# Causal attention: q and k split in their projected layout with stacks built by DMA, and the attention output normalised in place of the probabilities

## The diff under test

q and k are projected two heads at a time, and the high and low parts are now written in that layout, `hi` by ScalarE and `lo` by VectorE, both straight from the PSUM bank; the copy `raw` and the half-width operations are gone. Eight DMAs per pair of heads build the stacks `qks` and `ksw` from `hi` and `lo`. The next projection waits for `lo_ready` where it waited for `kept`. The probabilities stay unnormalised: the reciprocals of the sums are widened by GpSimd to 64 columns per head, transposed by TensorE behind the value products, copied by ScalarE to `scale`, and VectorE multiplies the output by `scale` when it takes it from PSUM. The slots of VectorE's work for the next pair move. Blank lines and the lists of semaphores are left out of the diff.

```diff
@@ -914,8 +914,8 @@
     ACT_SLOTS = (0, 3, 5, 6, 8, 9)
-    HIGH_SLOTS = (2, 4, 6, 8)
-    DVE_SLOTS = {0: 2, 1: 4, 2: 8, 3: 9, 6: 10, 7: 14}
+    DVE_SLOTS = {0: 1, 1: 4, 2: 6, 3: 7, 6: 10, 7: 14}
+    STACKS = 8
     def big(j):
@@ -925,19 +925,21 @@
-        qs = sb("qs", [P, 2, 2, S], F32R); ks = sb("ks", [P, 2, 2, S], F32R)
-        raw = sb("raw", [P, 2, 512])
+        qks = sb("qks", [P, 2, 2, 2, S], F32R)
         ksw = sb("ksw", [P, 2, 2, S], F32R)
+        hi = sb("hi", [P, 2, S], F32R); lo = sb("lo", [P, 2, S], F32R)
         v = sb("v", [P, 2, TB, P])
-        smin = sb("smin1", [P, UN]); sums = sb("sums1", [P, UN]); recip = sb("recip1", [P, UN])
+        smin = sb("smin1", [P, UN]); sums = sb("sums1", [P, TB, 2]); recip = sb("recip1", [P, TB, 2])
+        scale = sb("scale1", [P, 2 * P])
+        wide = sb("wide1", [P, TP, 2, 2, D1]); ones = sb("ones1", [P, 2, 2, D1])
         prob = [sb("prob_long", [P, 2, S]), sb("prob_short", [P, 2, HB * P])]
@@ -966,24 +968,44 @@
         def _(sp):
-            def swap(u):
+            def stack(u):
                 for h in range(2):
-                    sp.dma_start(ksw[h * D1:(h + 1) * D1, u].bitcast(F32), ks[(1 - h) * D1:(2 - h) * D1, u].bitcast(F32)).then_inc(swapped, 16)
-            sp.wait_ge(lo_ready, 2)
-            swap(0)
-            def step(it, u):
-                sp.wait_ge(lo_ready, 4 * it + 6)
-                swap(1 - u)
+                    mine, top, low = slice(h * D1, (h + 1) * D1), slice(0, D1), slice(D1, 2 * D1)
+                    sp.dma_start(qks[top, u, :, h, :].bitcast(F32), hi[mine].bitcast(F32)).then_inc(stacked, 16)
+                    sp.dma_start(qks[low, u, :, h, :].bitcast(F32), lo[mine].bitcast(F32)).then_inc(stacked, 16)
+                    sp.dma_start(ksw[top, u, h, :].bitcast(F32), lo[mine, 0].bitcast(F32)).then_inc(stacked, 16)
+                    sp.dma_start(ksw[low, u, h, :].bitcast(F32), hi[mine, 0].bitcast(F32)).then_inc(stacked, 16)
+            sp.wait_ge(lo_ready, 4)
+            stack(0)
+            def step(it, u):
+                sp.wait_ge(lo_ready, 4 * it + 8)
+                stack(1 - u)
             steps(sp, N, step)
-            sp.wait_ge(swapped, 2 * 16 * (N + 1))
+            sp.wait_ge(stacked, STACKS * 16 * (N + 1))
...
         def _(pool):
-            def step(it, u):
+            def widen(it, n):
+                ts = slice(2 * TPAIRS[n], 2 * TPAIRS[n] + 2)
+                pool.wait_ge(recip_ready, TP * it + n + 1)
+                after(pool, o_done, TP * (it - 1) + n + 1)
+                nc.gpsimd.tensor_tensor(wide[:, TPAIRS[n]], bc(recip[:, ts, :], 3, D1), ones[:], ALU.mult).then_inc(wide_ready, 1)
+            def stage(it, of):
                 pool.wait_ge(proj_done, 6 * (it + 1))
-                emit_stage(nc, m, batch_of(nxt(it)), pair_of(nxt(it))).then_inc(staged, 1)
+                emit_stage(nc, m, batch_of(of), pair_of(of)).then_inc(staged, 1)
+            def step(it, u):
+                for n in range(TP):
+                    if n == TP // 2:
+                        stage(it + 1, (it + 2) % N)
+                    widen(it, n)
+            nc.gpsimd.memset(ones[:], 1.0).then_inc(ones_ready, 1)
+            pool.wait_ge(ones_ready, 1)
+            stage(0, 1)
             steps(pool, N, step)
@@ -1012,7 +1034,7 @@
                 if 1 <= n <= 4:
-                    pe.wait_ge(kept, n)
+                    pe.wait_ge(lo_ready, n)
                 if n == 5:
@@ -1025,7 +1047,7 @@
                     elif n < 5:
-                        pe.wait_ge(kept, 4 * it + 4 + n)
+                        pe.wait_ge(lo_ready, 4 * it + 4 + n)
                     else:
@@ -1044,13 +1066,13 @@
                     e = min(o + 512, n)
-                    nc.tensor.matmul(bS[j % 2][:, o:e], qs[:, u, h, q], ks[:, u, h, o:e], start=True, stop=False, skip_group_check=True)
-                    nc.tensor.matmul(bS[j % 2][:, o:e], qs[:, u, h, q], ksw[:, u, h, o:e], start=False, stop=(e < n), skip_group_check=True)
+                    nc.tensor.matmul(bS[j % 2][:, o:e], qks[:, u, 1, h, q], qks[:, u, 0, h, o:e], start=True, stop=False, skip_group_check=True)
+                    nc.tensor.matmul(bS[j % 2][:, o:e], qks[:, u, 1, h, q], ksw[:, u, h, o:e], start=False, stop=(e < n), skip_group_check=True)
                 nc.tensor.matmul(bS[j % 2][:, n - P:n], core.identb[:], m.causal[:], start=False, stop=True, skip_group_check=True).then_inc(s_done, 1)
             def turn(it, u, j):
                 qt, h = UNITS[j]
-                pe.wait_ge(p_ready, UN * it + j + 1)
+                pe.wait_ge(exp_done, UN * it + j + 1)
                 after(pe, pT_act, UN * it + j - 1)
@@ -1072,13 +1094,15 @@
                                                 start=(k == 0), stop=(k == qt + 1), skip_group_check=True)
+                pe.wait_ge(wide_ready, TP * it + n + 1)
+                for t in range(2):
+                    last = nc.tensor.transpose(bO[:, (2 + t) * P:(3 + t) * P], wide[:, qt // 2, t].rearrange("p h d -> p (h d)"), core.ident[:])
                 last.then_inc(o_done, 1)
             def slot(it, u, j):
...
                     if j == 0:
-                        pe.wait_ge(lo_ready, 4 * it + 4)
-                        pe.wait_ge(swapped, 2 * 16 * (it + 1))
+                        pe.wait_ge(stacked, STACKS * 16 * (it + 1))
                     logits(it, u, j)
@@ -1105,19 +1129,15 @@
         def _(dve):
-            def low(u, n, before):
+            def low(n, before):
...
                 dve.wait_ge(hi_ready, before + 1)
-                for h in range(2):
-                    own, other = slice(h * D1, (h + 1) * D1), slice((1 - h) * D1, (2 - h) * D1)
-                    last = nc.vector.tensor_tensor((ks, qs)[w][other, u, h, cols], raw[own, n % 2, :], (ks, qs)[w][own, u, h, cols].bitcast(F32),
-                                                   ALU.subtract)
-                last.then_inc(lo_ready, 1)
+                nc.vector.tensor_tensor(lo[:, w, cols], bJ[:], hi[:, w, cols].bitcast(F32), ALU.subtract).then_inc(lo_ready, 1)
             for n in range(4):
-                low(0, n, n)
+                low(n, n)
             def add_output(it, n):
@@ -1126,7 +1146,7 @@
             def extra(it, u, n):
                 if n < 4:
-                    low(1 - u, n, 4 * it + 4 + n)
+                    low(n, 4 * it + 4 + n)
                 elif n >= 6 and (not isinstance(it, int) or it > 0):
@@ -1135,13 +1155,17 @@
-            def normalise(it, u, j):
-                qt, h = UNITS[j]
-                dve.wait_ge(exp_done, UN * it + j + 1)
-                nc.vector.reciprocal(recip[:, j:j + 1], sums[:, j:j + 1]).then_inc(recip_ready, 1)
-                dve.wait_ge(recip_ready, UN * it + j + 1)
-                p = prob[j % 2][:, j % NP // 2, 0:(qt + 1) * P]
-                nc.vector.tensor_scalar(p, p, recip[:, j:j + 1], None, ALU.mult).then_inc(p_ready, 1)
+            def reciprocals(it, n):
+                ts = slice(2 * TPAIRS[n], 2 * TPAIRS[n] + 2)
+                dve.wait_ge(exp_done, UN * it + LAST[n] + 1)
+                after(dve, wide_ready, TP * (it - 1) + n + 1)
+                nc.vector.reciprocal(recip[:, ts, :], sums[:, ts, :]).then_inc(recip_ready, 1)
+            def keep_output(it, u, n):
+                dve.wait_ge(scale_out, TP * it + n + 1)
+                after(dve, y_done, 2 * it - 2)
+                o = TPAIRS[n] * 2 * P
+                nc.vector.tensor_tensor(oT[:, u, o:o + 2 * P], bO[:, 0:2 * P], scale[:], ALU.mult).then_inc(o_out, 1)
             def evict(it, u, j):
@@ -1156,12 +1180,17 @@
             def slot(it, u, j):
...
                     smallest(it, u, j)
-                old = entered(it, u, j, 1)
-                if old and old[2] < UN:
-                    normalise(*old)
+                old = entered(it, u, j, 2)
+                n = complete(old)
+                if n is not None:
+                    reciprocals(old[0], n)
                 old = entered(it, u, j, TURN)
...
                     evict(*old)
+                old = entered(it, u, j, KEEP)
+                n = complete(old)
+                if n is not None:
+                    keep_output(old[0], old[1], n)
                 for n in DVE_SLOTS:
@@ -1170,25 +1199,18 @@
             steps(dve, N, step)
-            for j in range(UN, UN + VALUES):
+            for j in range(UN, UN + KEEP):
                 slot(N - 1, 1, j)
...
         def _(act):
-            def keep_projection(n, before):
-                after(act, lo_ready, before - 1)
-                nc.scalar.activation(raw[:, n % 2, :], bJ[:], ACT.Copy).then_inc(kept, 1)
-            def high(u, n, before):
+            def high(n, batches):
                 w, c = n // 2, n % 2
-                act.wait_ge(kept, before + 1)
-                for h in range(2):
-                    own = slice(h * D1, (h + 1) * D1)
```

(51 more changed lines are left out.)

## The computation

```python
q = jnp.einsum('bsd,hqd->bhsq', x, w_q)
k = jnp.einsum('bsd,hqd->bhsq', x, w_k)
v = jnp.einsum('bsd,hvd->bhsv', x, w_v)
scores = jnp.einsum('bhsq,bhtq->bhst', q, k)
masked = jnp.where(causal, -jnp.inf, scores)
weights = jax.nn.softmax(masked / jnp.sqrt(jnp.float32(dq)), axis=-1)
out = jnp.einsum('bhst,bhtv->bhsv', weights, v)
cat = out.transpose(0, 2, 1, 3).reshape(b, s, -1)
return jnp.einsum('bsf,df->bsd', cat, w_o)
```

## Where the time went without the edit

| | us |
|---|---|
| time, median of 3 (lowest to highest) | 2170.76 (2169.03 to 2171.59) |
| span of the profiled execution | 2173.5 |
| TensorE busy in the span | 1974.4 (91%) |
| VectorE busy | 1730.8 (80%) |
| ScalarE busy | 1335.7 (61%) |
| GpSimd busy | 317.5 (15%) |

### One profiled run, no edit

How to read it: one execution, slowest core, us unless ns; L and a number is a source line. 1 busy time by engine, 2 the same in 40 slices (tenths; PEclk the granted TensorE clock), 3 DMA queues, 4 the chain that set the end, 5 groups by cost and what they waited for, 6 DMA issues and landing times. The chain is left out here.

```text
span 2173.5 us, 49405 instructions
## 1 busy us (share of the span) xinstructions
PE 1974.4 (91%) x16242; PEld 1540.6 (71%) x16242; DVE 1730.8 (80%) x3866; ACT 1335.7 (61%) x3638; POOL 317.5 (15%) x358
## 2 busy tenths in 40 slices
PE   5878888888779999999999999999999978999999
PEld 3446666666657777777777777777777767888888
DVE  6878888888778989899999999999999956444444
ACT  1116667767468787878787878787878753222222
POOL 2313433443210101010101010101010100000000
PEclk9989999999689999999999999999999999999999
DMA  1000000000111010101010101010101020000000
GB/s 55 1 1 2 1 0 0 0 0 0 39 39 40 21 39 19 39 19 39 19 39 19 39 19 39 19 39 19 39 19 39 19 71 22 6 10 6 5 5 10
DMA packets 19125, 46.35 MB, mean 21 GB/s; under 512 B 2041, under 2 KB 12418, under 8 KB 14850
## 3 DMA queue, kind: packets, MB, share of 16 engines
q1 hardware_dynamic: 19074, 45.70, 8.8%
HBM read 9.00 MB, written 2.10 MB: 5 GB/s over the span
## 5 line engine op out<-in xcount | busy, mean ns | idle before, releaser
L1136 DVE TENSOR_REDUCE smin<-psum 128x1 f32<-128x1024 f32 (+7 forms) x512 | 384.7, 751 | 37.2 <-PE psum L1049 33.1
L1217 ACT ACTIVATE prob_long<-psum,smin 128x1024 f32<-128x1024 f32 (+3 forms) x256 | 244.3, 954 | 180.4 <-DVE smin L1136 178.8
L1047 PE MATMUL psum<-ks,qs 128*128 128x512 f32 (+3 forms) x768 | 296.6, 386 | 19.0 <-ACT prob_long L1217 17.4
L625 ACT ACTIVATE prob<-psum,smin 128x128 f32<-128x128 f32 x512 | 183.2, 385 | 148.0 <-DVE smin L574 148.0
L1369 ACT ACTIVATE sg<-psum 128x512 f32<-128x512 f32 x160 | 95.4, 597 | 269.8 <-PE psum L1322 231.3
L1048 PE MATMUL psum<-ksw,qs 128*128 128x512 f32 (+3 forms) x768 | 256.8, 347 | 0.0
L1378 DVE TENSOR_TENSOR g<-sg,psum 128x512 f32<-128x512 f32 x160 | 109.3, 684 | 180.4 <-ACT sg L1369 179.5
L1058 PE MATMUL psum<-ident,prob_long 128*128 128x128 f32 x1664 | 228.3, 275 | 1.2 <-ACT probT_long L1226 1.2
L1072 PE MATMUL psum<-probT_long,v 128*64 128x256 f32 (+1 forms) x1792 | 193.9, 367 | 0.4 <-ACT probT_long L1226 0.2
L1047 PEld LDWEIGHTS psum<-ks,qs 128*128 128x128 f32 x768 | 145.2, 189 | 59.4 <-ACT prob_long L1217 39.9
L1058 PEld LDWEIGHTS psum<-ident,prob_long 128*128 128x128 f32 x1664 | 177.8, 141 | 12.2 <-issue 10.8
(11 more groups left out here) (201 smaller groups left out, 4438.4 us busy)
## 6 DMA issues: line engine op xcount, KB each, us to landing
ksw<-ks SPq DMA_DIRECT2D x66, 512.0 KB, 5.4
out_x<-x SPq DMA_DIRECT2D x8, 256.0 KB, 2.3
ewraw<-in_w1T SPq DMA_DIRECT2D x4, 256.0 KB, 4.5
ewraw<-in_w3T SPq DMA_DIRECT2D x4, 256.0 KB, 5.0
w2s<-in_w2T SPq DMA_DIRECT2D x2, 512.0 KB, 6.2
x<-in_x SPq DMA_DIRECT2D x1, 512.0 KB, 3.8
we<-in_We SPq DMA_DIRECT2D x1, 512.0 KB
wraw<-in_w_qT SPq DMA_DIRECT2D x1, 512.0 KB, 4.1
```

The source lines that it names most:

```text
L625: last = nc.scalar.activation(prob[:, h, :], bS[g % 2][:, (h % Q4) * P:(h % Q4 + 1) * P], ACT.Exp, bias=smin[:, h:h + 1], scale=-1.0, accu ...
L1047: nc.tensor.matmul(bS[j % 2][:, o:e], qs[:, u, h, q], ks[:, u, h, o:e], start=True, stop=False, skip_group_check=True)
L1136: nc.vector.tensor_reduce(smin[:, j:j + 1], bS[j % 2][:, 0:(qt + 1) * P], AX.X, ALU.min).then_inc(smin_ready, 1)
L1217: nc.scalar.activation(prob[j % 2][:, j % NP // 2, 0:n], bS[j % 2][:, 0:n], ACT.Exp, bias=smin[:, j:j + 1], scale=-1.0, accum_out=sums[:, ...
```

## Forecast, written ahead of the run

TensorE was taken to bound the attention loop. Per pair +0.9 +6.2 -1.3 = +5.8 us, 186 over 32, plus 13 at the start on 2171 gave 2370; predicted 2365 us, range 2255 to 2430.

## Measured

Change in run time: +8.5%.

| | before | after |
|---|---|---|
| time, median (lowest to highest), us | 2171.18 (2169.03 to 2177.81) | 2357.51 (2354.48 to 2358.65) |
| ratio, with 95% interval | | 1.085 (1.083 to 1.0869) |
| span of the profiled execution, us | 2173.5 | 2356.7 |
| first projection to first logits, us | 14.34 | 29.52 |
| one pair of heads in the middle, us | 36.18 | 41.52 |

The kernel became slower by 186 us. The last two lines of the table are read from the two timelines and hold all of it: the start grew by 15.2 us, and 32 pairs grew by 5.34 us each, 171 us. The length of a pair is the distance from one start of GpSimd's staging to the next, over four pairs.

What follows compares the result with a forecast made beforehand.

Steps and rivals of the forecast that it cites:

- The forecast of these waits: Attention loop: each next projection waits for VectorE's subtraction, 1.3, 1.7, 1.6 and 1.6 us in slots 1, 4, 6, 7.
- VectorE's relief: Attention loop: no normalisation or half-width subtractions on VectorE, some 13 us per pair freed, but off TensorE's path.
- The way in which the time could have ended lower: Attention loop: freed VectorE subtracts early, TensorE never waits, its 1.7 us idle go, near 2150 us; faster 0.12.
- The start: Before the first pair: the DMAs of the stacks stand uncovered, about +13 us.
- the stacks land in time: Between pairs: 3 MB of stacks take about 16 us, with some 19 us until the next pair, so fit narrowly.
- The step that missed: Attention loop: old waits removed by the change, about 1.3 us per pair.
- 0.9 us of transposes per pair: TensorE in the attention loop: eight added transposes of reciprocals, about 0.9 us per pair.
- The length of a pair was also misread: Attention loop of the kernel before: a pair was taken as 37.5 us, with TensorE busy 35.81.
- 5.8 had been forecast: Attention loop: sum per pair, +0.9 transposes, +6.2 new waits, -1.3 old waits, is +5.8 us.

## Afterwards

### Why the prediction was right in its sum, and which step missed

The kernel went from 2171 to 2357.5 us, and 2365 us, with a range of 2255 to 2430, had been predicted.

**The main cause is that TensorE waits for VectorE's subtraction before it may project again.** In the new kernel that subtraction is the last reader of the one PSUM bank that all projections go through, and it stands last among VectorE's work of its slot (a pair's work is ordered in 16 slots). TensorE waited 5.6 us for it in each pair of heads, of 41.52 us, and not at all before. Two runs show that it is the cause. With the bank freed by a copy of ScalarE, as before the change, and all else as in the new kernel, the kernel took 2226.0 us, 131 us less. With the bank still held by both readers but the subtraction moved to the head of VectorE's slot, it took 2219.1 us, 138 us less.

**The forecast of these waits held, slot by slot.** It was read off the program order: VectorE takes its work in order, and what stands ahead of the subtraction needs results that TensorE has only just made: the minimum of new logits in slot 6, a copy of transposed probabilities in slots 1 and 7, the multiplied output in slot 4. Forecast were 1.3, 1.7, 1.6 and 1.6 us in slots 1, 4, 6 and 7, together 6.2; the timeline of one pair shows 1.18, 1.42, 1.67 and 1.38, together 5.65. The Trainium skill ("PSUM — Partial Sum Buffer", section "Engine vs sequencer instructions") says: "ScalarE/VectorE/GpSimdE queues are strict FIFO." The trace agrees: in slot 6 the high part was there at 1218.96 us and the subtraction began at 1221.44, right behind the minimum.

**VectorE's relief was rightly given no worth of its own.** VectorE's work in a pair fell from 32.9 to 20.8 us, and the kernel slowed by 8.5%. It was TensorE that bounded the loop, idle 1.7 us of 36.2 before. The way in which the time could have ended lower was said to be that a less busy VectorE reaches the subtraction early. It is less busy and does not, since the work ahead of the subtraction waits for TensorE itself, in slot 4 by way of ScalarE's `scale`.

**The start was about right.** All of the stacks, 3 MB, must land before the first logits, and 13 us were forecast for that. From the first projection to the first logits it is 29.52 us where it was 14.34, 15.2 us more: TensorE stood idle 12.47 us for the last DMA, and each projection before that now waits for the subtraction too. Of the 15.2 us, 12.3 are the longer wait for DMAs (12.47 against 0.20 us) and 2.9 the four longer waits between projections (1.41 against 0.69 us each). After the first pair the stacks land in time, as forecast, but hardly: from the first issue to the first logits that waited for them there were 17.3 us (606.88 to 624.22), where 16 had been estimated, and in the loop there are 17.8 us from the first issue at 1225.45 us to the next pair's logits at 1243.24, not 19.

**The step that missed is the one on the waits that the change removes.** The new normalisation was in the sum as 0.9 us of transposes per pair against 1.3 us of old waits that would go, a small gain. In the kernel before, TensorE waited 1.57 us per pair: 0.70 for the copy of the output out of PSUM, 0.45 for an exponential and 0.42 for the copy of values that frees the bank. In the new kernel the last two are gone, but the wait for the output stayed at 0.72 us, now for VectorE's multiplication, which must wait for ScalarE's `scale` before the next value products may start. So TensorE's idle time other than for the bank fell by 0.95 us (1.68 to 0.73), not by 1.3.

Put alone into the kernel before, the new normalisation gained nothing: that kernel took 2218.0 us, 45 us more. The eight transposes did cost 0.9 us per pair, but TensorE's idle time rose from 1.68 to 2.22 us. The wait for the output grew from 0.70 to 0.85 us, and a new one of 0.85 us came up for ScalarE's copy of a projection, which the timeline traces to the same chain: VectorE stands idle 1.71 us for `scale`, the minimum and the exponential behind it come later, and ScalarE's half-width copies, which go ahead of the copy that frees the bank, start 0.1 us before the projection ends, where they started 1.1 us before it.

The miss did not show in the total because it is small (0.35 us per pair, 11 us over 32) and other terms erred the other way, which is luck: the waits on the bank were put at 6.2 instead of 5.6 us, and TensorE's own work grew by 0.69 us in the trace of the new kernel, not 0.9. The length of a pair was also misread, 37.5 us where the distance from one pair's start to the next gives 36.18, which did not enter the sum.

**The account.** By the trace of the new kernel a pair grew by 5.34 us: 5.60 of waits on the bank and 0.69 of TensorE's work, less 0.95 of other waits; 5.8 had been forecast. Over 32 pairs that is 171 us, and with 15.2 us at the start 186, the measured difference. The runs do not simply add to this. The normalisation alone cost 45 us, of which 27 (0.85 us, 32 times) are the wait for a copy that the new kernel no longer makes. The copy that frees the bank gave back 131 us, but it also shortened the start, from 29.52 to 27.96 us, and brought waits of its own: it took away 5.60 us of waits per pair and the pair became 4.13 us shorter, with 1.05 us of new waits for exponentials, which on that run's timeline stand behind the copy (0.60 us) in ScalarE's queue, and 0.35 for the stacks. Moving the subtraction to the head of its slot took away 3.95 us and the pair became 4.24 us shorter. What the new split of q and k costs or gives without the new normalisation was not tried.

### What to carry to other kernels

Before an engine is given a second read of a buffer that the bounding engine waits for, write down what stands ahead of that read in its queue, and which of that work the bounding engine itself releases; a low busy share says nothing about it. Where the second read can't be avoided, put it at the head of its slot, or let a short copy free the buffer. And count what a cure puts on other engines: the copy took away 5.6 us of waits and gave back 4.13, as exponentials then stood behind it, while the mere reordering took away 3.95 us and gave back 4.24.

### What the runs showed of the hardware

A subtraction of VectorE that reads two SBUF tensors took 0.69 us as a rule in the kernel before, but up to 2.54 us when it met GpSimd's addition of two SBUF tensors:

```profile
1215.11 2.37 POOL L774 TENSOR_TENSOR xsb<-xh,xl 128x1024 f32 x1
...
1215.49 3.23 DVE L1115 TENSOR_TENSOR qs<-raw,qs 64x512 fp32r<-64x512 f32 x2
```

In the kernel after, where it reads one operand from PSUM, none of the 132 subtractions took over 0.69 us. That alone does not show that the operand matters, as in one pair of its timeline the last subtraction ended at 1225.42 us and GpSimd's addition began only at 1231.07. But a subtraction from 1205.19 to 1205.87 us ran there beside GpSimd's widening of the reciprocals (1204.32 to 1205.50), and none of the 128 widenings of that kernel took over 0.61 us. In the kernel before with the new normalisation alone, GpSimd's widening met a subtraction of two SBUF tensors and took up to 1.11 us instead of 0.61. The Trainium skill ("SBUF — State Buffer", section "Who interferes with whom") states that of the engines only the port pair shared by VectorE and GpSimd contends, and that one holds it to the exclusion of the other; the trace agrees with the long and the short durations, and shows delays on either side.

The stacks need nearly all that the DMA engines give while they run. In this stretch, from the first issue of a pair, the DMA share is 0.92 at 190 GB/s (the row gives the stretch and its length, busy us of PE, PEld, DVE, ACT and POOL, the granted clock, the DMA share and GB/s), and of the eight issues on the one queue the first two take 0.62 us each and the later ones 1.3 to 2.4 us:

```profile
1225.50:1241.60 16.10, 15.67 (x129) 13.00 (x130) 7.43 (x15) 9.39 (x23) 4.52 (x7) 1.00 0.92 190
```
```profile
1225.45 0.62 SPq L974 DMA_DIRECT2D qks<-hi  x1
...
1228.94 2.39 SPq L977 DMA_DIRECT2D ksw<-hi  x1
```

The next pair's logits begin at 1243.24 us, 17.8 us behind the first issue. With the bank freed by a copy the logits began 17.3 us behind it (1201.65 to 1218.96) and TensorE waited 0.35 us per pair for these DMAs.
